# Local attention layers: the mask written into the score banks by ScalarE, and a new order of the slots on three engines

## What was changed

ScalarE gets a function `seed_scores`, which copies the bfloat16 mask, spread over eight units, into both score banks. In slots 1 to 3 of a step it does so after the exponentials of the slot before, and TensorE's two mask matmuls there become one of two zero columns that adds to what is in the bank. In slot 0 TensorE still writes the mask. Of the mask only the first two tiles are read, since the others equal the second. The list of every slot on TensorE, VectorE and ScalarE is written out in a new order, with some functions split in two (the inverse norms, the copies of q and k, the halves of the turns), and `JOBS` follows it. VectorE's multiplication of the centred tile by the inverse deviation (`scale_centred`) moves from the start of a step to the end of the step before.

```diff
+        def band(n):
+            n = min(n, 1) if isinstance(n, int) else 1
+            return mask[:, n:n + 1, :]
...
+        SEEDED = 1
         JOBS = [("v", 0), ("o2", 0), ("qkt", 0), ("qkt", 1), ("g", 0), ("g", 1), ("pt", 0), ("pt", 1), ("g", 2),
-                ("v", 1), ("o2", 1), ("qkt", 2), ("qkt", 3), ("a", 0), ("a", 1), ("pt", 2), ("pt", 3), ("a", 2),
+                ("a", 0), ("v", 1), ("qkt", 2), ("o2", 1), ("a", 1), ("qkt", 3), ("pt", 2), ("a", 2), ("pt", 3),
                 ("v", 2), ("o2", 2), ("qkt", 4), ("qkt", 5), ("w2", 0), ("pt", 4), ("pt", 5), ("wo", 0),
-                ("v", 3), ("o2", 3), ("qkt", 6), ("qkt", 7), ("mean", 0), ("pt", 6), ("pt", 7), ("var", 0), None, None]
+                ("v", 3), ("qkt", 6), ("qkt", 7), ("mean", 0), ("o2", 3), ("pt", 6), ("pt", 7), ("var", 0), None, None]
...
 TensorE, scores(s):
-                    need(pe, exp_done, *tile, b)
-                    for i in range(2):
-                        if i == 1:
-                            need(pe, qkt_sb, *tile, 2 * b + 2)
-                        pe.matmul(ps_s[:, i, :], identb[:], mask[:, bass.ds(tile[1], 1), :].broadcast_to([P, PAIRS, P]),
-                                  start=True, stop=False, skip_group_check=True)
+                    if s >= SEEDED:
+                        need(pe, seed_done, *tile, s - SEEDED + 1)
+                        need(pe, qkt_sb, *tile, 2 * b + 2)
+                        pe.matmul(ps_s[:, 0, 0:2], identb[:], nothing[:], start=False, stop=False, skip_group_check=True)
+                    else:
+                        need(pe, exp_done, *tile, b)
+                        for i in range(2):
+                            if i == 1:
+                                need(pe, qkt_sb, *tile, 2 * b + 2)
+                            pe.matmul(ps_s[:, i, :], identb[:], band(tile[1]).broadcast_to([P, PAIRS, P]),
+                                      start=True, stop=False, skip_group_check=True)
...
 TensorE, the slots:
-                for s in range(B):
-                    if tile0 is not None:
-                        project_qk(s)
-                        project_v(s)
-                    weigh_values(s)
-                    turn_qk(s)
...
-                    scores(s)
...
-                    turn_probs(s)
...
+                new_v(0)
+                new_qk(0)
+                weigh_values(0)
+                turn_qk(0)
+                gate(0)
+                gate(1)
+                turn_probs(0, (0,))
+                scores(0)
+                turn_probs(0, (1,))
+                gate(2)
+
+                new_qk(1)
+                linear(0)
+                new_v(1)
+                turn_qk(1, (0,))
+                weigh_values(1)
+                linear(1)
+                turn_qk(1, (1,))
+                turn_probs(1, (0,))
+                linear(2)
+                scores(1)
+                turn_probs(1, (1,))
+
+                new_v(2)
+                new_qk(2)
+                weigh_values(2)
+                turn_qk(2)
+                out_mlp()
+                turn_probs(2, (0,))
+                scores(2)
+                turn_probs(2, (1,))
+                out_attention()
+
+                new_qk(3)
+                new_v(3)
+                turn_qk(3)
+                mean()
+                weigh_values(3)
+                scores(3)
+                turn_probs(3)
+                variance()
...
 VectorE, the slots:
+                layer_norm()
+                sum_exponentials(0)
+                reciprocals(0)
+                summed_squares(0)
+                normalised(0)
+                maxima(0)
+                cosines(0)
+                turned_sum(0)
+
+                gated(0)
+                keep_values(1)
+                sum_exponentials(1)
+                reciprocals(1)
+                summed_squares(1)
+                gated(1)
+                normalised(1)
+                cosines(1)
+                maxima(1)
+                turned_sum(1)
+                gated(2)
+
+                sum_exponentials(2)
+                reciprocals(2)
+                summed_squares(2)
+                normalised(2)
+                maxima(2)
+                cosines(2)
+                layer_out()
+                turned_sum(2)
+
+                sum_exponentials(3)
+                reciprocals(3)
+                attention_out()
+                summed_squares(3)
+                centre()
+                normalised(3)
+                if ahead is not None:
+                    stage(*ahead)
+                cosines(3)
+                maxima(3)
+                turned_sum(3)
+                scale_centred()
...
 ScalarE:
+                def seed_scores(s):
+                    tile, b = item(cur, s, 1)
+                    if tile is None:
+                        return
+                    need(act, exp_done, *tile, b)
+                    act.activation(ps_s[:].rearrange("p a (u k) -> p (a u) k", k=P),
+                                   band(tile[1]).broadcast_to([P, UNITS, P]), ACT.Copy).then_inc(seed_done.sem, 1)
...
+                keep_values(0)
+                squares(0)
+                keep_outputs(0)
+                keep_q(0)
+                keep_k(0)
+                log_norms(0)
+                inverse_norms(0)
+                gelu(0)
+                gelu(1)
+                keep_probs(0)
+                gelu(2)
+                act.preload_act_table_set("natural_log_exp_and_others")
+                exponentials(0)
+                seed_scores(1)
+
+                squares(1)
+                keep_q(1)
+                keep_outputs(1)
+                log_norms(1)
+                inverse_norms(1)
+                keep_k(1)
+                keep_probs(1)
+                exponentials(1)
+                seed_scores(2)
+
+                keep_values(2)
+                squares(2)
+                keep_outputs(2)
+                keep_q(2)
+                log_norms(2)
+                keep_k(2)
+                inverse_norms(2)
+                exponentials(2)
+                keep_probs(2, (0,))
+                seed_scores(3)
+                keep_probs(2, (1,))
+
+                squares(3)
+                keep_values(3)
+                keep_q(3)
+                keep_k(3)
+                log_norms(3)
+                inverse_norms(3)
+                keep_outputs(3)
+                square_centred()
+                keep_probs(3)
+                deviation()
+                exponentials(3)
```

More of the change, by code:

```diff
@@ L87, in program @@
         eps = sb("eps", [P, 1])
+        nothing = sb("nothing", [P, 2], BF16)
         wqkv_s = sb("wqkv_s", [P, 3 * INNER])
@@ L196, in program @@
         v_sb = [one(f"v_sb{b}", 1) for b in range(B)]
+        seed_done = one("seed_done", 3)
         s_ps = one("s_ps", 4)
@@ L240, in program @@
         o_out = [sem(f"o_out{i}") for i in range(2)]
-        N_MEMSET = 11
+        N_MEMSET = 12
         gw_in = sem("gw_in")
@@ L286, in program @@
                        esum_done, rsum_done, y1_done, hc_done, hn_done, glu_done, yo_done],
-            "scalar": [rn_log, rn_done, sq_done, qkt_sb, pt_sb, o2_sb, v_sb[0], v_sb[2], v_sb[3], exp_done, hq_done, lnv_done, rstd_done,
+            "scalar": [rn_log, rn_done, sq_done, qkt_sb, pt_sb, o2_sb, v_sb[0], v_sb[2], v_sb[3], exp_done, seed_done, hq_done, lnv_done, rstd_done,
                        gelu_done],
@@ L662, in project_v @@
                 def project_v(s):
-                    bank_free(pe, cur, "v", s)
-                    pe.matmul(bank("v", s), hs[:, s, :], wqkv_s[:, 2 * INNER:], start=True, stop=True).then_inc(v_ps.sem, 1)
-                def project_qk(s):
                     if s == 0:
@@ L670, in project_qk @@
                         need(pe, hs_ready, *tile0, 1)
+                    bank_free(pe, cur, "v", s)
+                    pe.matmul(bank("v", s), hs[:, s, :], wqkv_s[:, 2 * INNER:], start=True, stop=True).then_inc(v_ps.sem, 1)
+                def project_qk(s):
                     need(pe, qkn_done, *tile0, s)
@@ L676, in project_qk, with turn_qk @@
                     last.then_inc(qk_ps.sem, 1)
-                def turn_qk(s):
+                def turn_qk(s, halves=(0, 1)):
                     tile, b = item(cur, s, 1)
@@ L682, in turn_qk @@
                         return
-                    for j in range(2):
+                    for j in halves:
                         need(pe, (rot_done, rotk_done)[j], *tile, b + 1)
@@ L709, in scores, with turn_probs @@
                     last.then_inc(s_ps.sem, 1)
-                def turn_probs(s):
+                def turn_probs(s, halves=(0, 1)):
                     tile, b = item(cur, s, 2)
@@ L714, in turn_probs @@
                         return
-                    for h in range(2):
+                    for h in halves:
                         need(pe, p_norm, *tile, 2 * b + h + 1)
@@ L789, in variance, with new_qk, new_v @@
```

(50 more changed lines are left out.)

## The computation

```python
x = x + 0.5 * local_block(layernorm(x))      # 2 layers
x = x + global_attention(layernorm(x))       # 16 heads of 8, causal
x = x + 0.5 * local_block(layernorm(x))      # the same 2 layers

def layer(x):                                # of a local block
    q, k, v = split(shift_token(x) @ wqkv)   # 8 heads of 64
    q, k = rotary(l2norm(q) * qs, l2norm(k) * ks)
    sim = q @ k.T                            # windows of 64 queries against 128 keys:
    sim = where(mask, -huge, sim)            #   their own window and the one before
    x = x + (softmax(sim) @ v) @ wo
    h = layernorm(shift_token(x)) * g + b
    a, gate = split(h @ w1 + b1)             # 2 x 341
    return x + (a * gelu(gate)) @ w2 + b2
```

## Baseline

| | |
|---|---|
| time, median of 3 runs | 2324.08 us (2323.6 to 2324.79) |
| the profiled execution | 2330.45 us, span 2328.7 us |
| TensorE matmul busy | 2080.2 us, 89% |
| TensorE weight load busy | 1077.4 us, 46% |
| VectorE busy | 1658.9 us, 71% |
| ScalarE busy | 1490.1 us, 64% |
| GpSimd busy | 996.5 us, 43% |
| mean granted TensorE clock | 0.954 |

### One profiled run, no edit

How to read it: one execution, slowest core, us unless ns; L and a number is a source line. 1 busy time by engine, 2 the same in 40 slices (tenths; PEclk the granted TensorE clock), 3 DMA queues, 4 the chain that set the end, 5 groups by cost and what they waited for, 6 DMA issues and landing times. The chain is left out here.

```text
span 2328.7 us, 46500 instructions
## 1 busy us (share of the span) xinstructions
PE 2080.2 (89%) x16800; PEld 1077.4 (46%) x16800; DVE 1658.9 (71%) x1935; ACT 1490.1 (64%) x3194; POOL 996.5 (43%) x861
## 2 busy tenths in 40 slices
PE   4589999999999876999999999868999999999996
PEld 2255555555555423334344343324555555555553
DVE  2478788887888637766666766347878888888883
ACT  4677677677777532366665666646776777677673
POOL 0376676666667404000000000008666676676660
PEclk8699999999999977699999999979999999999997
DMA  3011111111111004011110110011111111111111
GB/s 100 7 29 27 23 23 23 40 40 25 23 23 24 20 25 150 22 43 30 35 42 23 42 43 22 1 32 24 25 26 23 23 41 32 33 23 23 23 26 41
DMA packets 55790, 75.50 MB, mean 32 GB/s; under 512 B 8814, under 2 KB 28098, under 8 KB 55654
## 3 DMA queue, kind: packets, MB, share of 16 engines
q1 hardware_dynamic: 55653, 73.68, 12.3%
HBM read 30.79 MB, written 8.39 MB: 17 GB/s over the span
## 5 line engine op out<-in xcount | busy, mean ns | idle before, releaser
L1235 DVE TENSOR_REDUCE nm<-psr 128x1 f32<-128x640 f32 (+6 forms) x352 | 353.1, 1027 | 142.4 <-PE psr L862 141.1
L1576 POOL TENSOR_TENSOR t<-qkn,rope_n 128x512 f32<-128x512 f32 x256 | 396.3, 1569 | 99.8 <-DVE qkn L1048 99.8
L1563 POOL TENSOR_TENSOR pr<-pr,psum_e 128x512 f32<-128x512 f32 x256 | 261.6, 1043 | 369.6 <-DVE psum_e L1026 369.3
L1419 ACT ACTIVATE pr<-ps,nmax 128x128 f32<-128x128 f32 x1024 | 278.2, 387 | 10.5 <-DVE nmax L1076 10.1
L674 PE MATMUL ps<-wqkv_s,hs 128*128 128x512 f32 x512 | 249.1, 610 | 25.9 <-DVE hs L1007 11.8
L1407 ACT ACTIVATE prT<-psr 128x512 f32<-128x512 f32 x256 | 140.0, 596 | 195.2 <-PE psr L719 194.2
L1493 ACT ACTIVATE y_in<-ps 128x512 f32<-128x512 f32 x308 | 177.5, 597 | 130.9 <-PE ps L885 110.3
L1582 POOL TENSOR_TENSOR t<-t 128x512 f32<-128x512 f32 x128 | 221.3, 1729 | 85.4 <-DVE t L1058 76.7
L1599 POOL COPY gel<-y_att 128x256 f32<-128x256 f32 x16 | 6.4, 402 | 529.3 <-PE ps L898 529.2
L1493 ACT ACTIVATE t<-ps 128x512 f32<-128x512 f32 (+2 forms) x290 | 144.8, 529 | 114.1 <-PE ps L885 79.4
L1076 DVE TENSOR_REDUCE nmax<-ps 128x8 f32<-128x1024 f32 x128 | 155.8, 1218 | 72.2 <-PE ps L705 72.1
(11 more groups left out here) (180 smaller groups left out, 4265.9 us busy)
## 6 DMA issues: line engine op xcount, KB each, us to landing
vprev<-vown SPq DMA_DIRECT2D x260, 128.0 KB, 2.3
prT<-scratch_q SPq DMA_DIRECT2D x24, 144.0 KB
pr<-scratch_k SPq DMA_DIRECT2D x24, 144.0 KB
wqkv_s<-wqkv SPq DMA_DIRECT2D x4, 768.0 KB, 4.5
qkn<-scratch_q SPq DMA_DIRECT2D x20, 144.0 KB
vown<-scratch_k SPq DMA_DIRECT2D x20, 144.0 KB
oT<-scratch_q SPq DMA_DIRECT2D x20, 144.0 KB
qT<-scratch_k SPq DMA_DIRECT2D x20, 144.0 KB
```

What stands on the lines that cost most here:

```text
L1235: dve.tensor_reduce(nm[:, g % 2, heads[0]:heads[0] + len(heads), t], where[:, :, 0:(t + 1) * P] if 2 <= t < 4 else flat, axis=AX, op=ALU.m ...
L1419: last = act.activation(pr[:, u, j, :], ps_s[:, j // 4, (j % 4) * P:(j % 4 + 1) * P], ACT.Exp, bias=nmax[:, u, j:j + 1])
L1563: pool.tensor_tensor(half, half, psum_e[:, b % 2, 1, 4 * h:4 * h + 4].unsqueeze(2).broadcast_to([P, 4, P]), ALU.mult).then_inc(p_norm.sem, 1)
L1576: pool.tensor_tensor(dst, src, tab, ALU.mult).then_inc(t2_done.sem, 1)
```

## On the chip

Slower: a run takes 2.0% more time than it did.

| | before | after |
|---|---|---|
| time, median | 2324.43 us | 2370.56 us (2369.52 to 2372.24) |
| ratio | | 1.0197, 95% interval 1.0185 to 1.0209 |

The change makes the kernel 2% slower. Forecast were 2234 us and a range of 2190 to 2300 us.

A forecast was written before the change was run, and what follows sets the result against it. The prediction took TensorE to set the time of the local layers. Gains of 1.5 us (masks) and 1.6 us (order) less 0.3 us (copies) made 2.8 us a step, times 32, 90 us: 2234 us, range 2190 to 2300.

The forecast's parts named there:

- TensorE for the limit: In the local layers TensorE sets the time, busy for 235 of 244 us at the full clock, ScalarE for 174.
- Cost of the copies: On ScalarE, three added copies of about 1.06 us each, 3.2 us a step; returning wait costs 0.3 us a step.
- Masks off TensorE: In three of four slots TensorE loses two mask matmuls, 0.5 us a slot without the wait, saving 1.5 us a step.
- The new order: On TensorE, turns of probabilities and MLP matmuls fill waits, and the tile is normalised a step earlier: 1.6 us a step gained.
- The waits named: TensorE's waits for keys (22.7 us in 11 steps) and the normalised tile (7.5 us) bound the order's gain at 2.7 us a step.
- The strongest counter-case: ScalarE's longer chain makes scores wait about 3 us a step more than the gain: about 2345 us; chance of slower 0.08.

## Afterwards

### Why the prediction was wrong

**The main cause.** ScalarE's mask copies of slots 1 and 2 lie on a chain of ScalarE and VectorE work that sets the step, and they lengthen it. With the new order and all masks left on TensorE the kernel took 2329.5 us, as long as the kernel before (ratio 1.0003). With the three copies put back as idle writes to SBUF, which nothing waits for, it took 2384.0 us: 54.5 us for 96 copies, 0.57 us a copy of 1.08 us. With the copy of slot 3 alone it took 2332.9 us; ScalarE otherwise waits 3.9 us there for the maxima. The step does not grow by the delay alone. In the changed kernel a first-layer step is 1.02 us longer than with the order alone: 0.37 us because the maxima of slot 2 start later, and 0.65 us because a VectorE sum behind them, now beside GpSimd's products, takes 1.57 instead of 0.92 us.

**What bounds the kernel.** The prediction took TensorE for the limit, because its matmuls were busy for 235 of 244 us, and reckoned as if it stayed the limit. That was the first step that failed. In five steps of the changed kernel matmul busy time falls from 214.0 to 209.9 us while the steps grow from 223.8 to 226.7 us. The second layer, where VectorE has one more operation in a step, tells the limit too. Before, five steps took 223.8 us in the first layer and 223.6 us in the second, so that operation stood beside the limit. With the order alone they take 221.6 and 224.4 us and after the whole change 226.7 and 230.4 us, so it stands on it, and the order alone put it there. The chain of ScalarE and VectorE lay close behind TensorE: with the order alone a first-layer step got 0.4 us shorter, and no more. The Trainium skill warns of the reading ("Perfetto Trace Analysis", section "Identifying the Most-Contended Engine": matmul busy share is no good measure of the headroom, the share of weight loading is one). This trace agrees as far as it goes: weight loads were busy for 121.8 of 223.8 us in the kernel before, little over half.

**Cost of the copies.** The prediction saw that each copy stands between the exponentials and the next Square, and took 0.3 us a step off for it, because ScalarE was busy for only 174 of 244 us. Measured were 54.5 us over 32 steps, 1.7 us a step, and this term is what made the change a loss. Room on an engine as a share of a stretch is no room at a place. From the inverse norms of slot 0 through the gelus, two table loads of 1.28 us and the exponentials to the Square of slot 1, ScalarE had no gap into which a copy could go.

**Masks off TensorE.** Forecast were 1.5 us a step. From the kernel with idle copies and all masks on TensorE (ratio 1.0237) to the changed kernel (1.0197) it is about 9 us, 0.3 us a step. The scores of slot 2 did come sooner, so that the maxima start 0.45 us earlier than with idle copies; elsewhere TensorE still waits for probabilities and for the attention output, and there an earlier end of its masks can only be a longer wait, which no run shows by itself.

**The new order.** Forecast were 1.6 us a step from waits that it covers. The waits named did shrink (in 500 us of the changed kernel the 7.5 us of idle matmuls for the normalised tile no longer show, and at the scores 22.7 us of idle weight loading for the key copy are 7.6), but with the order alone the time did not change. Other waits came: 13.7 us for GpSimd's normalised probabilities and 6.4 us for the attention output in 500 us with the order alone. VectorE's list got longer in time: 190.7 us busy in five steps against 181.1, nearly all of it the cosines, now beside GpSimd's products (1.78 us each on average against 1.32).

The three misses, 1.4 us a step for the copies, 1.2 us for the masks and 1.6 us for the order, make 4.2 us, and the 136.6 us between forecast and measurement are 4.3 us a step.

**The other side.** The strongest counter-case was named, ScalarE's longer chain through exponentials, mask copy, Square and key copy, which was to make the scores wait about 3 us a step more than the gain. The chain was the right one, but the wait came elsewhere: the scores wait less for the key copy than before (7.6 us of idle weight loading in 500 us against 22.7), and what starts later are the maxima of slot 2. Its price of 2345 us does not follow from its condition either: 3 us a step are 96 us, about 2420 us, and 2345 us is a net loss of 0.65 us a step. Measured was a net loss of 1.4 us, in a case that got a chance of 0.08.

The three parts as ratios: order alone 1.0003, with idle copies 1.0237, with the masks off TensorE as well 1.0197. That they add up in this way is an account of these three kernels; the parts act on the same chain and need not add in another order. How much the VectorE list alone costs stays open: with VectorE's old list the kernel took 2671 us, since that list and TensorE's new one hold each other up.

### What to carry to other kernels

Before work is moved to an engine with a low busy share, follow that engine's list through one period and look for the gap at the very place where the work would go: here a copy was nearly free where the engine waited 3.9 us, and three copies a step cost over half their length, most of it at the two places without such a gap. A limit holds only as far as the next chain behind it, which a busy share does not show. The idle copy into a tile that nobody reads prices an engine's time apart from any new dependence, and belongs at the start of such a change. Its price still holds what the shift does to the other engines: here 0.75 of 1.56 us a step were VectorE cosines that ran longer beside GpSimd's products.

### What the runs showed of the hardware

VectorE and GpSimd held each other up more than expected. VectorE's cosines (two SBUF inputs, 1,024 elements) after the change, and GpSimd's products by the same tables, from the two timelines:

```profile
1809.45 2.26 DVE L1096 TENSOR_TENSOR t<-qkn,rope_n 128x1024 f32<-128x1024 f32 x1
...
1819.45 1.22 DVE L1096 TENSOR_TENSOR t<-qkn,rope_n 128x1024 f32<-128x1024 f32 x1
```

```profile
1808.13 2.49 POOL L1692 TENSOR_TENSOR t<-qkn,rope_n 128x512 f32<-128x512 f32 x2 [1.23 <-DVE qkn L1086]
...
1819.49 3.53 POOL L1692 TENSOR_TENSOR t<-qkn,rope_n 128x512 f32<-128x512 f32 x2 [1.66 <-DVE qkn L1086]
```

Where GpSimd was first (1808.13 to 1810.62 us), the cosines took 2.26 us and ended 1.09 us after GpSimd's end. Where the cosines came 0.04 us earlier, they took 1.22 us and GpSimd's pair 3.53 instead of 2.49 us. Over 500 us the mean of the cosines rose from 1.344 to 1.715 us. The Trainium skill ("SBUF — State Buffer", section "SBUF: two separate sides") tells of a pair of ports that these two engines share, held by one for a whole instruction while the other stands still; both cases here look like that.

ScalarE's copy of 1,024 bfloat16 elements into PSUM took about as long as its Square of 1,024 float32 elements out of it. Groups of the kernel after, 1700 to 2200 us:

```profile
L1448 ACT ACTIVATE sqk<-ps 128x1024 f32<-128x1024 f32 x44 | 45.4, 1032 | 5.9 <-PE ps L682 5.9
...
L1512 ACT ACTIVATE ps<-mask 128x1024 f32<-128x1024 bf16 x32 | 33.5, 1047 | 0.7
```
